# Two heads in one 32-partition slot for the scores of layer 1

## The diff under test

Heads 2j and 2j+1 share one slot. The key side of a slot holds the 8 content dimensions of both heads and the rotary part once; the query side of each head holds its own 8 content dimensions, zeros for the neighbour's, and its rotary part. A sequence then has 6 projection steps of 512 columns instead of 8: two query steps and one key step. Scores go in macros of eight heads: 12 matmuls of 512 columns (both heads' queries, four slots in turn, keys 0 to 127), then 12 of 256 columns into the same four banks once VectorE has clipped the first. The clip and the exponential have three pieces of 1,024 columns in a macro instead of four of 768 in two units. The split halves lie in a ring of three sequences, and the order of work on each engine goes by macros, four a tile.

```diff
-                for half in range(2):
-                    o = (GROUPS * half + g) * P
+                for half in range(HALVES):
+                    o = (HALVES * ((side - 1) % SIDES) + half) * P
                     for i, (w, xs) in enumerate(((wqkv_hi, axh), (wqkv_lo, axh), (wqkv_hi, axl))):
                         mm = pe.matmul(ps[:, bank, half * T:(half + 1) * T], w[:, o:o + P], xs[:, par, toks], start=(i == 0), stop=(i == 2))
...
-            def scores(t, par, u):
-                k = t * 8 + u
-                b, g = u // 4, u % 4
-                pe.wait_ge(a_lo, k + 1)
-                for pair in range(2):
-                    if k >= 1:
-                        pe.wait_ge(a_cl, 2 * k - 1 + pair)
-                    for first_key in (0, P):
-                        at = 0 if first_key == 0 else T
-                        for i, (keys, queries) in enumerate(((KEY_HI, QUERY_HI), (KEY_HI, QUERY_LO), (KEY_LO, QUERY_HI))):
-                            for h in (2 * pair, 2 * pair + 1):
-                                rows = slice(SLOT * h, SLOT * h + SLOT_COLS)
-                                mm = pe.matmul(ps[:, 2 + h, at:at + T - first_key], dense[rows, b, keys, g, first_key:first_key + P],
-                                               dense[rows, b, queries, g, first_key:T], start=(i == 0), stop=(i == 2))
-                    mm.then_inc(a_s, 1)
+            def scores(k, dst, keys, queries, signals):
+                ring, j = k // HALVES % RING, k % HALVES
+                for i, (kp, qp) in enumerate(((HI, HI), (HI, LO), (LO, HI))):
+                    for q in range(4):
+                        rows = slice(SLOT * q, SLOT * q + SLOT)
+                        at = QUERY + HALVES * j
+                        mm = pe.matmul(dst(q), dense[rows, ring, kp, KEY + j, keys], dense[rows, ring, qp, at:at + 2, queries],
+                                       start=(i == 0), stop=(i == 2))
+                        if i == 2 and q in signals:
+                            mm.then_inc(a_s, 1)
+
+            def first_scores(k):
+                pe.wait_ge(a_lo, SIDES * (k // HALVES) + 2 + k % HALVES)
+                if k >= 1:
+                    pe.wait_ge(a_cl, 3 * k)
+                scores(k, lambda q: ps[:, 2 + q, :].rearrange("p (i t) -> p i t", i=2), slice(0, P), slice(0, T), (1, 3))
+
+            def second_scores(k):
+                pe.wait_ge(a_cl, 3 * k + 2)
+                scores(k, lambda q: ps[:, 2 + q, 0:T].rearrange("p (i t) -> p i t", i=2), slice(P, T), slice(P, T), (3,))
...
+            def clip_first(k, pair):
+                if k >= 2 and pair == 0:
+                    dve.wait_ge(a_av, k - 1)
+                dve.wait_ge(a_s, 3 * k + pair + 1)
+                dve.scalar_tensor_tensor(probs_first[:, k % 2, 2 * pair:2 * pair + 2, :, :].rearrange("p q i t -> p (q i) t"),
+                                         ps[:, 2 + 2 * pair:4 + 2 * pair, :].rearrange("p q (i t) -> p (q i) t", i=2), -CLIP, first_limits,
+                                         ALU.max, ALU.min).then_inc(a_cl, 1)
+
+            def clip_second(k):
+                dve.wait_ge(a_s, 3 * k + 3)
+                dve.scalar_tensor_tensor(probs_second[:, k % 2, :, :, :].rearrange("p q i t -> p q (i t)"), ps[:, 2:6, 0:T], -CLIP, second_limits,
                                          ALU.max, ALU.min).then_inc(a_cl, 1)
...
 TensorE's order in a macro:
                     if live(s - 1):
+                        first_scores(k)
...
+                    if live(s) and (s, m) != (1, 0):
+                        project(s, par, steps_at(m)[0])
...
+                        weigh(s - 1, 1 - par, m - 1)
+                    if live(s - 1):
+                        second_scores(k)
+                    if live(s) and m % 2 == 0:
+                        project(s, par, steps_at(m)[1])
...
 VectorE's order in a macro:
+                        clip_first(k, 0)
...
+                        clip_first(k, 1)
+                    if live(s):
+                        rotate(s * STEPS + steps_at(m)[0])
+                    if live(s - 1):
+                        clip_second(k)
+                    if live(s) and m % 2 == 0:
+                        rotate(s * STEPS + steps_at(m)[1])
+                    if m % 2 == 0 and is_seq(n):
                         normalise(n)
```

More of the change, by code:

```diff
@@ L23 @@
 HEADS, DH, DR = 16, 8, 4
-GROUPS = HEADS // 4
+HALVES = 2
 SLOT = 32
@@ L38 @@
 ROPE = 8
-SLOT_COLS = DH + ROPE * (DR // 2)
+MACROS = 2 * SEQS
+SIDES = 3
+STEPS = SIDES * SEQS
+RING = 3
 Q_DIM = [0, 0, 1, 1, 0, 0, 1, 1]
@@ L71 @@
 RSTD_AT = 4
[L73 removed]
+FIRST_BANKS = (1, 2, 3, 4, 5, 6)
 EARLY = 4
@@ L77 @@
 SLOTS = CHUNKS + 5
[L78 to L82, removed]
+C_TAB = 768
+C_TABK, C_TABQ = C_TAB, C_TAB + T
+C_LIM = C_TAB + 2 * T
+HI, LO = range(2)
+KEY, QUERY = 0, HALVES
+C_STEP = C_LIM + 2 * T
 C_COLS = C_STEP + 3
@@ L279, in project_bank, with steps_at, slots @@
         def project_bank(r):
-            return FIRST_BANKS[r] if r < 8 else 1
+            return FIRST_BANKS[r] if r < STEPS else 1
+        def steps_at(m):
+            return ((0, 1), (2,), (3, 4), (5,))[m]
+        def slots(r, part):
+            n, side = r // SIDES, r % SIDES
+            return dense[:, n % RING, part, HALVES * side:HALVES * side + HALVES, :].rearrange("p k t -> p (k t)")
         def out_bank(n):
@@ L503, in hidden_low_part, with low_half @@
                 pool.tensor_tensor(hl[:, c % 4, :], h32[:, c % 2, :], hh[:, c % 4, :].bitcast(F32), ALU.subtract).then_inc(m_lo, 1)
-            def low_half(s, u):
-                r = s * 8 + u
-                b, g = u // 4, u % 4
+            def low_half(r):
                 pool.wait_ge(a_hi, r + 1)
-                pool.tensor_tensor(dense[:, b, 1:4:2, g, :], rot[:, u % 2, :].rearrange("p (k t) -> p k t", k=2),
-                                   dense[:, b, 0:4:2, g, :].bitcast(F32), ALU.subtract).then_inc(a_lo, 1)
+                pool.tensor_tensor(slots(r, LO), rot[:, r % 2, :], slots(r, HI).bitcast(F32), ALU.subtract).then_inc(a_lo, 1)
             def phase3(s, par):
-                for u in range(8):
+                for m in range(MACROS):
                     if live(s):
-                        low_half(s, u)
-                    if u == (2 if s else 3) and live(s + 1):
+                        for p in steps_at(m):
+                            low_half(s * STEPS + p)
+                    if m == 1 and live(s + 1):
                         norm_rstd(pool, norms[2], s + 1, 1 - par)
-                    if u == 3 and 1 <= s < NT - 1:
+                    if m == 1 and 1 <= s < NT - 1:
                         norm_apply(pool, norms[2], s + 1, 1 - par)
-                    if s == NT and u == 2:
+                    if s == NT and m == 1:
                         last_norm(0, OWN_TURN)
-                    if u == (5 if s < NT else 4) and live(s - 3):
+                    if m == 2 and live(s - 3):
                         last_rstd(s - 3)
@@ L623, in own_high_part, with exp_first, exp_second, high_half @@
                 act.activation(xh, ps[:, 1, :], ACT.Copy).then_inc(own_hi, 1)
-            def exps(k):
-                for pair in range(2):
[L628 to L638, removed]
+            def exp_first(k, pair):
+                act.wait_ge(a_cl, 3 * k + pair + 1)
+                p = probs_first[:, k % 2, 2 * pair:2 * pair + 2, :, :].rearrange("p q i t -> p (q i t)")
+                act.activation(p, p, ACT.Exp, scale=12.0 ** -0.5).then_inc(a_p, 1)
+            def exp_second(k):
+                act.wait_ge(a_cl, 3 * k + 3)
+                p = probs_second[:, k % 2, :, :, :].rearrange("p q i t -> p (q i t)")
+                act.activation(p, p, ACT.Exp, scale=12.0 ** -0.5).then_inc(a_p, 1)
+            def high_half(r):
+                n = r // SIDES
+                act.wait_ge(a_qk, r + 1)
+                if n >= RING:
+                    act.wait_ge(a_s, 3 * HALVES * (n - RING + 1))
+                act.activation(slots(r, HI), rot[:, r % 2, :], ACT.Copy).then_inc(a_hi, 1)
             def copy_logits(t):
@@ L669, in phase3 @@
             def phase3(s, par):
[L670 to L673, removed]
+                for m in range(MACROS):
+                    k = (s - 1) * MACROS + m
+                    n = SEQS * (s - 2) + m // 2
+                    if live(s) and m == (1 if s else 2):
                         copy_v(s, par)
                     if live(s - 1):
-                        exps(k)
+                        exp_first(k, 0)
+                        exp_first(k, 1)
+                    if m % 2 and is_seq(n):
+                        copy_oT(n)
@@ L677, in phase3 @@
                     if live(s):
[L678 to L681, removed]
+                        high_half(s * STEPS + steps_at(m)[0])
+                    if live(s - 1):
+                        exp_second(k)
+                    if live(s) and m % 2 == 0:
+                        high_half(s * STEPS + steps_at(m)[1])
```

(75 more changed lines are left out.)

139 lines of the change are left out of this document (65 added, 74 removed).

## The computation

```python
def _L1_attn_ref(x, W_DQ, W_UQ, W_QR, W_DKV, W_UK, W_UV, W_KR, W_O):   # 16 heads, D_H = 8, D_HR = 4
    c_q = x @ W_DQ
    Qc = (c_q @ W_UQ).reshape(B, S, N_HEADS, D_H).transpose(0, 2, 1, 3)
    Qr = rope((c_q @ W_QR).reshape(B, S, N_HEADS, D_HR).transpose(0, 2, 1, 3))
    c_kv = x @ W_DKV
    Kc = (c_kv @ W_UK).reshape(B, S, N_HEADS, D_H).transpose(0, 2, 1, 3)
    Kr = rope((x @ W_KR)[:, None, :, :])
    Kr = jnp.broadcast_to(Kr, (B, N_HEADS, S, D_HR))
    V = (c_kv @ W_UV).reshape(B, S, N_HEADS, D_H).transpose(0, 2, 1, 3)
    Q, K = jnp.concatenate([Qc, Qr], -1), jnp.concatenate([Kc, Kr], -1)
    scores = jnp.clip(jnp.einsum('bhqd,bhkd->bhqk', Q, K), -80.0, 80.0)
    scores = jnp.where(causal, scores, -jnp.inf)
    weights = jax.nn.softmax(scores / jnp.sqrt(12.0), axis=-1)
    attn = jnp.einsum('bhqk,bhkd->bhqd', weights, V)
    return attn.transpose(0, 2, 1, 3).reshape(B, S, N_HEADS * D_H) @ W_O

x = x + layer-0 attention(layernorm(x))      # a recurrence over T = 256, not touched here
x = x + layer-0 gated FFN(layernorm(x))      # not touched
x = x + _L1_attn_ref(layernorm(x), ...)      # the part that changes; x is (16, 256, 128)
x = x + layer-1 experts(layernorm(x))        # 8 experts, with a threshold over all logits; not touched
```

## The kernel as it stood

| | |
|---|---|
| time, median of 2 runs | 532.67 us (522.93 to 542.4) |
| profiled execution, its own time | 521.41 us |
| span of its slowest core in the profile | 519.6 us |
| busy in the span: TensorE, VectorE, ScalarE, GpSimd | 437.7, 428.0, 266.2, 253.7 us |
| first and last start of a score matmul (the 64 units) | 204.2 and 429.9 us |
| chain of waits, by engine | TensorE 53%, VectorE 26%, issue 10%, GpSimd 5%, ScalarE 2% |
| chain of waits, TensorE's first lines | scores 15%, projection 10%, weighing 9% |
| granted TensorE clock, stretches from 230 to 440 us | 1.00 |

### One profiled run, no edit

One profiled execution on the slowest core, in us unless ns is written; L12 is line 12 of the kernel. 1 busy time (PEld: TensorE's weight loads), 2 busy tenths in 40 slices (PEclk: granted clock), 3 DMA queues, 4 the chain that ended last, 5 costly groups with the idle time before them and its releaser, 6 DMA issues.

```text
span 519.6 us, 10999 instructions; the slowest of 8 cores (514.4 to 519.6 us)
## 1 busy us (share of the span) xinstructions
PE 437.7 (84%) x4235; PEld 351.8 (68%) x4235; DVE 428.0 (82%) x984; ACT 266.2 (51%) x435; POOL 253.7 (49%) x251
## 2 busy tenths in 40 slices
PE   4797677746797886999999999999999998898771
PEld 1575566635677786788788887888888776765551
DVE  4699999987789874779799888979787887589997
ACT  2222222221132333677767767776766766467572
POOL 1244444534532453363736666484752743456563
PEclk9979999996799896599999999999999999889997
DMA  8911111171112219800000000000000000000000
GB/s 223 272 42 42 40 42 41 42 221 63 75 48 81 82 36 294 319 3 2 3 1 1 3 3 3 1 3 2 3 1 3 1 3 1 0 1 1 1 2 20
DMA packets 9987, 26.27 MB, mean 51 GB/s; under 512 B 816, under 2 KB 2352, under 8 KB 9680
## 3 DMA queue, kind: packets, MB, share of 16 engines
q1 hardware_dynamic: 9936, 25.57, 15.2%
HBM read 16.92 MB, written 8.65 MB: 49 GB/s over the span
## 4 chain that ended last, share of the span: by engine, by line
PE 53%; DVE 26%; issue 10%; POOL 5%; ACT 2%; DVEq 0%; POOLq 0%
PE ps L1293 15%; PE ps L1266 10%; PE ps L1308 9%; DVE search_halves L1092 3%; DVE xn L330 3%; DVE sa L790 3%; PE ps L1277 2%; DVE rec L793 2%; DVE small L1105 2%; PE ps L1244 2%; PE ps L1322 2%; PE ps L1189 1%; PE ps L1336 1%; POOL rstd L319 1%; PE ps L337 1%
## 5 line engine op out<-in xcount | busy, mean ns | idle before, releaser
L933 DVE SCALAR_TENSOR_TENSOR probs<-ps,cst 128x768 f32<-128x768 f32 x128 | 117.4, 950 | 41.7 <-PE ps L1293 40.9
L630 ACT ACTIVATE probs<-probs 128x768 f32<-128x768 f32 x128 | 107.9, 844 | 57.7 <-DVE probs L933 56.6
L510 POOL TENSOR_TENSOR dense<-rot,dense 128x512 fp32r<-128x512 f32 x64 | 81.9, 1286 | 107.8 <-ACT dense L638 107.8
L1293 PE MATMUL ps<-dense 24*128 24x256 f32 (+1 forms) x1536 | 87.0, 291 | 0.6 <-DVE probs L933 0.5
L1293 PEld LDWEIGHTS ps<-dense 24*128 24x128 f32 x1536 | 77.9, 193 | 12.0 <-issue 9.9
L1308 PE MATMUL ps<-probs,vx 128*32 128x256 f32 (+1 forms) x1024 | 56.0, 338 | 1.4 <-ACT ot L714 0.9
L503 POOL TENSOR_TENSOR hl<-h,hh 128x512 fp32r<-128x512 f32 x32 | 41.1, 1285 | 27.6 <-ACT hh L655 27.3
L638 ACT ACTIVATE dense<-rot 128x512 fp32r<-128x512 f32 x64 | 39.9, 623 | 23.7 <-DVE rot L908 21.8
L319 POOL TENSOR_TENSOR rstd<-vareps,minus_half 128x4 f32<-128x4 f32 x24 | 24.5, 1019 | 55.9 <-DVE vareps L312 55.8
L330 DVE TENSOR_SCALAR xn<-x,moments,rstd 128x128 f32<-128x128 f32 x72 | 45.3, 738 | 6.4 <-POOL rstd L319 6.4
L908 DVE TENSOR_TENSOR rot<-ps,cst 128x512 f32<-128x512 f32 x64 | 43.5, 681 | 3.8 <-PE ps L1266 3.8
(11 more groups left out here) (180 smaller groups left out, 985.6 us busy)
## 6 DMA issues: line engine op xcount, KB each, us to landing
expert_weights_split<-halves SPq DMA_DIRECT2D x16, 512.0 KB, 2.7
raw<-w_dram SPq DMA_DIRECT2D x2, 2048.0 KB, 11.7
w1h<-expert_weights_split SPq DMA_DIRECT2D x4, 512.0 KB, 13.2
w1l<-expert_weights_split SPq DMA_DIRECT2D x4, 512.0 KB, 14.3
w2h<-expert_weights_split SPq DMA_DIRECT2D x4, 512.0 KB, 15.1
w2l<-expert_weights_split SPq DMA_DIRECT2D x4, 512.0 KB, 16.7
cst<-consts_dram SPq DMA_DIRECT2D x1, 833.5 KB, 8.6
wts<-weights_in_dram SPq DMA_DIRECT2D x1, 576.0 KB, 6.5
```

The costliest lines, as they stand in the source:

```text
L510: pool.tensor_tensor(dense[:, b, 1:4:2, g, :], rot[:, u % 2, :].rearrange("p (k t) -> p k t", k=2), dense[:, b, 0:4:2, g, :].bitcast(F32), ...
L630: act.activation(p, p, ACT.Exp, scale=12.0 ** -0.5).then_inc(a_p, 1)
L933: dve.scalar_tensor_tensor(probs[:, k % 4, 2 * pair:2 * pair + 2, :], ps[:, 2 + 2 * pair:4 + 2 * pair, 0:KEPT], -CLIP, limits, ALU.max, AL ...
L1293: mm = pe.matmul(ps[:, 2 + h, at:at + T - first_key], dense[rows, b, keys, g, first_key:first_key + P], dense[rows, b, queries, g, first_k ...
```

## On the chip

New time over old: 0.985, so faster.

The changed kernel takes 0.985 of the time before (95% interval 0.979 to 0.991), 1.5% less. The profiled execution took 518.36 us against 521.41; 492 was forecast, with a range of 476 to 510. Both kernels have executions in which some cores run at a lower clock and the time is longer (533.74 us once in eleven for the changed kernel, about 540 in most of the kernel before), and they are left out of every comparison here. The ratio rests on few executions of the kernel before, 522.93 and 530.14 us; the lowest ones, 521.41, 521.63 and 522.93, put the gain nearer 3 us.

A forecast was written before the change was run, and what follows sets the result against it. TensorE bounds before, VectorE after: about 5.5 us plus 0.5 us of waits, 6.0 us a macro, 1.05 less. Over 32 macros 33 us, adjusted for pipeline filling and ends: 521 less 29, 492 us, range 476 to 510.

The forecast's parts named there:

- TensorE the limit before, VectorE after: Where the change acts: TensorE bounds before, busy 29.92 of 30 us; relieved to about 5.6 us a macro, VectorE becomes the bound.
- TensorE's savings: Per macro: score matmuls from about 2.4 to 1.2–1.4 us, 1.1 saved; 9 projection matmuls for 12, 0.4 us less.
- VectorE at 5.5 us a macro: VectorE falls from 5.95 us: three clips 3.7 for 3.8 us, rotation 1.5 times instead of twice, 0.34 less.
- the 7.05 us for eight heads: Time of eight heads before: 64 units from 204.2 to 429.9 us, 3.5 us each.
- The gaps between VectorE and TensorE at 0.5 us a macro: Scores and clips wait for each other, with little VectorE work to fill either gap: 0.5 us added, 6.0 us a macro.
- The strongest way to the other side: Four slots overlap no more than two; scores stay 2.4 us, exposed between clips: 7.2 us a macro, about 526 us.

## Afterwards

### Why the prediction was wrong

The direction was right and the size was not: 29 us less were forecast, 492 us, and the profiled execution came to 518.4, 3 us less. The main cause is a wait that the new order of work made where one tile of 512 tokens hands over to the next. The changed kernel turns (transposes) the next tile's input at the very end of a tile, 0.5 us ahead of the next tile's first scores; before, it was 4.1 us ahead. VectorE must subtract in that input before it may clip these scores, and it stood idle for 1.49 us at each handover. With the turn and ScalarE's copy behind it moved ahead, and nothing else changed, the kernel took 504.65 us, and 502.1 against 518.5 when the two were measured side by side. That is 14 to 16 of the 26 us between forecast and result.

Step by step, with what was forecast first. A macro is the work on eight heads, and a tile has four.

- **TensorE the limit before, VectorE after: half right.** TensorE was busy 29.61 of 29.69 us in a steady tile before. After, VectorE leads the chain of waits with 41%, but neither engine is full: in a tile of 27.74 us they are busy 23.34 and 23.51. The forecast's own loads, 5.6 us a macro for TensorE and 5.5 for VectorE, already stood that close, and its sum took the smaller one as the limit.
- **TensorE's savings: a small miss.** The scores of eight heads were to fall from about 2.4 us to between 1.2 and 1.4, 1.1 less. From their start to that of the work behind them they took 0.90 + 0.56 us, against 2 times 1.2 before: 0.9 less, to 1.46 us (1.6 by the modelled durations of the profile). It cost next to nothing: with a third of the score matmuls left out a steady tile lost only 0.2 of 27.7 us. The 12 matmuls of 512 columns take these 0.90 us in four slots. Full-array matmuls of 256 columns start 0.12 us apart, so by estimate 12 of 512 columns in sequence would take about 2.8 us, and four slots overlap about 3.1 times, not 4. The Trainium skill, "TensorE: Matmul & The Clock Gate", Part 3, gives a measured 3.07 for four row slots with 512 columns; the trace agrees.
- **VectorE at 5.5 us a macro: mis-sized, but harmless.** The price of each piece held (1.22 us a clip, 0.68 a rotation). But the 7.05 us for eight heads, from which the load was derived, was an average that counts the first tiles, of 28.3 us, and the last, which has no projections. A steady tile before took 29.69 us, 7.42 for eight heads, and VectorE was busy 25.04 us in it. Less what the change takes off by the forecast (about 0.44 us a macro), that leaves 23.3 us and not 22; measured 23.5. So VectorE's load is 1.5 us a tile above the forecast. The tile before is 1.5 us above 4 times 7.05 as well, so this error is in both times and leaves the saving as it was.
- **The gaps between VectorE and TensorE at 0.5 us a macro: the step that failed.** It counted the gaps inside a macro and none at the seam between tiles. Idle time of VectorE in a tile was 27.74 - 23.51 = 4.2 us, not 2.0, and this is the whole of the saving that a tile missed: 2.0 us in place of 4.2. The late turn is 1.45 of it: with the turn moved a tile takes 26.29 us. Most of the other 0.7 to 0.8 us is a wait of about 1 us in a tile's first macro, where the value projection keeps the second scores back. With that projection moved behind the second scores VectorE waited 1.01 us for the rotation's input in its place. The seventh tile, which turns no input for a next one, saved 3.9 us.
- **The clock: absent from the sum.** It was 1.00 before and was taken to stay. TensorE is now busy 84% of a tile at full clock, and the granted clock falls to 0.50 for some 3 us in places, so that from 230 to 400 us it averages 0.93 on the slowest core. From first to last score that core took 221.8 us where a core at 0.99 took 213.4. With ten matmuls a tile added in TensorE's idle time, whose results nobody reads, every core had 0.98 or 0.99 and the time was 513.45 us: about 5 us come from the clock alone. With the turn moved the clock was 0.96 to 0.98. So its 14 to 16 us are 9 from six shorter handovers, and the clock is the likely source of the rest; the two were not separated in that run.
- **The strongest way to the other side: wrong mechanism.** It was that the slots do not overlap more than two, and that the scores lie exposed, 526 us. They did overlap, and their length hardly matters.

With the turn moved, 10 to 13 us above the forecast are left. A steady tile then saves 3.4 us in place of 4.2, some 6 us over eight tiles by estimate; the rest was not taken apart and stays open.

Set against the slowest core before, the books of the slowest core now close: 12.3 us saved between first and last score, as on the core whose clock held; 8.4 lost, which the added matmuls show to be the clock; 2.8 lost behind the last score; 1.9 gained ahead of the first: 3.0 us. The cause of the 2.8 us is open. The clock speaks for itself in part: from 415 to 432 us it is 0.70 on this core, and was 1.00 from 430 to 446 us before; and in the same execution two cores with 0.86 in the 12 us behind their last score took 90.0 and 90.1 us from there to the end, near the 89.7 before. But with the ten matmuls added a core with 0.86 in that stretch took 93.2. No run tested it.

### What to carry to other kernels

When a full engine is relieved, do not price only its work. Walk each engine's program order across the seam of the loop, and put down for every hand-over how much other work each engine still has when it starts. The time from the turn to its use alone does not tell: it was 2.7 us with the wait and 2.6 without. Order that was harmless at two short units may be a wait at one long macro, and a few lines moved here gave 14 to 16 us where the change itself gave about 3. Take the loads of the engines and the time they stand in from one steady iteration and not from an average with the first or last in it. And an engine that was kept at its full clock by being the bottleneck may lose it when it no longer is.

### What the runs showed of the hardware that was not expected

- Adding matmuls made the kernel faster. Ten matmuls of 256 columns (1.46 us) in each handover wait took the time from about 518 to 513.45 us. The granted clock from 230 to 400 us rose from 0.93 to 0.95 on seven of the cores to 0.98 or 0.99 on all.
- The same program on the same chip in the same execution had a clock of 0.99 on one core and 0.93 on another in that stretch, with 213.4 and 221.8 us for the same work.
- A drop came behind waits of under 2 us: on core 0 the weight load ahead of the value projection stood idle 1.88 us, and 2 us later the clock was 0.50 for about 3 us. The same wait on core 2 was followed by no drop. What decides between them stays open.
